# Two local transformers: the last turns of the software pipeline in orders of their own, and the last two feed-forwards in other PSUM banks

## The diff under test

The loop ends after its 48th turn. What the six turns after it did is written out, for each of PE, ACT, DVE and POOL, as one list named `finish`, in which the lags are counted from turn 48 (lag 1 is the last sequence, 47, and lag 2 the one before it) and the steps of different turns are interleaved; the steps are the same ones. In the last two sequences, the output projection and the feed-forward are written to the projections' banks, `pj[0]` and `pj[1]`, instead of `fb`, and wait for the last projection in place of the residual of the sequence before. All other places that read or write the feed-forward's bank use `feed_bank(e)` likewise. The lists below are cut to their ends (the POOL list is left out).

```diff
+OWN_BANKS = 2
...
-        def pipeline(eng, iteration, at_start=lambda n: None):
+        def pipeline(eng, iteration, at_start=lambda n: None, finish=None):
...
-            for n in range(SEQS + TAIL):
+            for n in range(SEQS if finish else SEQS + TAIL):
                 iteration(runner(n, n % 2))
                 at_start(n)
+            if finish:
+                finish(runner(SEQS, SEQS % 2))
...
+        def feed_bank(e):
+
+            return fb if e < SEQS - OWN_BANKS else pj[e % 2]
...
-                    pe.wait_ge(s["z_ready"], B + e)
+                    if e < SEQS - OWN_BANKS:
+                        pe.wait_ge(s["z_ready"], B + e)
+                    else:
+                        pe.wait_ge(s["rotated"], QK_UNITS * SEQS)
+                        pe.wait_ge(s["v_ready"], V_UNITS * SEQS)
...
-                        ins = nc.tensor.matmul(fb[own, 0:L], wo[:, j, own], oT[:, j, :], start=(j == 0), stop=(j == INNER // P - 1),
+                        ins = nc.tensor.matmul(feed_bank(e)[own, 0:L], wo[:, j, own], oT[:, j, :], start=(j == 0), stop=(j == INNER // P - 1),
...
-            pipeline(pe, iteration)
...
+            def finish(run):
+                run(out_project, 6, 1)
...
+                run(down, 4, 0)
+                run(score, 2, 3)
+                run(out_project, 3, 0)
+                run(out_project, 3, 1)
+                run(turn_qk, 1, 1)
+                run(turn_z, 3, 0)
+                run(turn_probs, 2, 1)
+                run(turn_z, 3, 1)
+                run(project_v, 1, 0)
+                run(score, 1, 0)
+                run(project_v, 1, 1)
+                run(weigh, 2, 0)
+                run(turn_x, 3, 0)
+                run(turn_probs, 2, 2)
+                run(turn_x, 3, 1)
+                run(project_v, 1, 2)
+                run(turn_qk, 1, 2)
+                run(weigh, 2, 1)
+                run(up, 3, 0)
+                run(turn_qk, 1, 3)
+                run(turn_probs, 2, 3)
+                run(weigh, 2, 2)
+                run(project_v, 1, 3)
+                run(up, 3, 1)
+                run(turn_probs, 1, 0)
+                run(score, 1, 1)
+                run(weigh, 2, 3)
+                run(score, 1, 2)
+                run(out_project, 2, 0)
+                run(out_project, 2, 1)
+                run(score, 1, 3)
+                run(up, 3, 2)
+                run(weigh, 1, 0)
+                run(turn_z, 2, 0)
+                run(turn_z, 2, 1)
+                run(turn_probs, 1, 1)
+                run(down, 3, 0)
+                run(turn_probs, 1, 2)
+                run(weigh, 1, 1)
+                run(turn_x, 2, 0)
+                run(turn_probs, 1, 3)
+                run(turn_x, 2, 1)
+                run(weigh, 1, 2)
+                run(up, 2, 0)
+                run(weigh, 1, 3)
+                run(out_project, 1, 0)
+                run(out_project, 1, 1)
+                run(up, 2, 1)
+                run(turn_z, 1, 0)
+                run(turn_z, 1, 1)
+                run(up, 2, 2)
+                run(turn_x, 1, 0)
+                run(turn_x, 1, 1)
+                run(down, 2, 0)
+                run(up, 1, 0)
+                run(up, 1, 1)
+                run(up, 1, 2)
+                run(down, 1, 0)
+
+            pipeline(pe, iteration, finish=finish)
...
-            pipeline(act, iteration)
...
+                run(copy_qk, 1, 4)
+                run(copy_probs, 2, 5)
+                run(copy_qk, 1, 5)
+                run(gelu, 3, 0)
+                run(copy_probs, 2, 6)
+                run(gelu, 3, 1)
+                run(copy_qk, 1, 6)
+                run(copy_probs, 2, 7)
+                run(copy_qk, 1, 7)
+                run(gelu, 3, 2)
+                run(copy_v, 1, 2)
+                run(copy_probs, 1, 0)
+                run(copy_probs, 1, 1)
+                run(copy_v, 1, 3)
+                run(exps, 1, 2)
+                run(exps, 1, 3)
+                run(exps, 1, 4)
+                run(exps, 1, 5)
+                run(exps, 1, 6)
+                run(exps, 1, 7)
+                run(copy_probs, 1, 2)
+                run(copy_probs, 1, 3)
+                run(scale_tokens, 2, 0)
+                run(copy_probs, 1, 4)
+                run(copy_probs, 1, 5)
+                run(copy_probs, 1, 6)
+                run(bias_xn, 2, 0)
+                run(copy_probs, 1, 7)
+                run(gelu, 2, 0)
+                run(gelu, 2, 1)
+                run(gelu, 2, 2)
+                run(scale_tokens, 1, 0)
+                run(bias_xn, 1, 0)
+                run(gelu, 1, 0)
+                run(gelu, 1, 1)
+                run(gelu, 1, 2)
+
+            pipeline(act, iteration, finish=finish)
...
+                run(recip, 2, 2)
+                run(rotate, 1, 7)
+                run(residual1, 3, 0)
+                run(stats, 3, 0)
+                run(aggregate, 3, 0)
+                run(recip, 2, 3)
+                run(maxima, 1, 0)
+                run(maxima, 1, 1)
+                run(copy_o, 2, 0)
+                run(recip, 1, 0)
+                run(copy_o, 2, 1)
+                run(copy_o, 2, 2)
+                run(maxima, 1, 2)
+                run(maxima, 1, 3)
+                run(copy_o, 2, 3)
+                run(maxima, 1, 4)
+                run(maxima, 1, 5)
+                run(recip, 1, 1)
+                run(gate, 3, 0)
+                run(maxima, 1, 6)
+                run(maxima, 1, 7)
+                run(residual1, 2, 0)
+                run(gate, 3, 1)
+                run(recip, 1, 2)
+                run(copy_o, 1, 0)
+                run(gate, 3, 2)
+                run(stats, 2, 0)
+                run(recip, 1, 3)
+                run(aggregate, 2, 0)
+                run(copy_o, 1, 1)
+                run(copy_o, 1, 2)
+                run(copy_o, 1, 3)
+                run(residual2, 3, 0)
+                run(residual1, 1, 0)
+                run(stats, 1, 0)
+                run(aggregate, 1, 0)
+                run(gate, 2, 0)
+                run(gate, 2, 1)
+                run(gate, 2, 2)
+                run(gate, 1, 0)
+                run(residual2, 2, 0)
+                run(gate, 1, 1)
+                run(gate, 1, 2)
+                run(residual2, 1, 0)
+
+            pipeline(dve, iteration, finish=finish)
```

More of the change, by code:

```diff
@@ L1207, in other_ropes @@
                     nc.gpsimd.tensor_scalar(cols[:, :, 7], cols[:, :, 7], -1.0, None, ALU.mult).then_inc(s["gain_ok"], 1)
-            pipeline(pool, iteration, other_ropes)
+            def finish(run):
+                run(add_parts, 4, 6)
+                run(root, 4, 0)
+                run(root, 4, 1)
+                run(root, 4, 2)
+                run(root, 4, 3)
+                run(root, 4, 4)
+                run(root, 4, 5)
+                run(root, 4, 6)
+                run(root, 4, 7)
+                run(root, 4, 8)
+                run(root, 4, 9)
+                run(root, 4, 10)
+                run(root, 4, 11)
+                run(root, 4, 12)
+                run(scale, 4, 2)
+                run(scale, 4, 3)
+                run(add_parts, 4, 7)
+                run(norm_p, 5, 2)
+                run(add_parts, 3, 0)
+                run(norm_p, 5, 3)
+                run(norm_p, 5, 4)
+                run(norm_p, 5, 5)
+                run(scale, 4, 6)
+                run(std, 6, 0)
+                run(add_parts, 3, 1)
+                run(norm_p, 5, 6)
+                run(add_parts, 3, 2)
+                run(scale, 4, 7)
+                run(norm_p, 5, 7)
+                run(add_parts, 3, 3)
+                run(add_parts, 3, 4)
+                run(norm_p, 4, 0)
+                run(add_parts, 3, 5)
+                run(norm_p, 4, 1)
+                run(add_parts, 3, 6)
+                run(add_parts, 3, 7)
+                run(root, 3, 0)
+                run(root, 3, 1)
+                run(root, 3, 2)
+                run(root, 3, 3)
+                run(root, 3, 4)
+                run(root, 3, 5)
+                run(root, 3, 6)
+                run(root, 3, 7)
+                run(root, 3, 8)
+                run(root, 3, 9)
+                run(root, 3, 10)
+                run(root, 3, 11)
+                run(root, 3, 12)
+                run(norm_p, 4, 2)
+                run(norm_p, 4, 3)
+                run(scale, 3, 2)
+                run(scale, 3, 3)
+                run(scale, 3, 6)
+                run(add_parts, 2, 0)
+                run(std, 5, 0)
+                run(norm_p, 4, 4)
+                run(norm_p, 4, 5)
+                run(add_parts, 2, 1)
+                run(scale, 3, 7)
+                run(norm_p, 4, 6)
+                run(add_parts, 2, 2)
+                run(add_parts, 2, 3)
+                run(norm_p, 4, 7)
+                run(norm_p, 3, 0)
+                run(norm_p, 3, 1)
+                run(add_parts, 2, 4)
+                run(add_parts, 2, 5)
+                run(add_parts, 2, 6)
+                run(root, 2, 0)
```

(300 more changed lines are left out.)

168 lines of the change are left out of this document (157 added, 11 removed).

## The program it belongs to

```python
for layer in range(6):
    q, k, v = split(shift_tokens(x) @ Wqkv[layer])
    q, k = rotary(l2norm(q) * qs), rotary(l2norm(k) * ksc)
    x = x + local_attention(q, k, v) @ Wo[layer]      # softmax over the window before and the own one
    hg = layernorm(x) @ W1[layer] + b1[layer]
    a, gate = split(hg)
    x = x + (a * gelu(gate)) @ W2[layer] + b2[layer]
```

## The kernel as it stood

| what | before |
|---|---|
| time, median of 3 | 4089.36 us |
| profiled execution: its own time / its span | 4093.68 / 4091.9 us |
| busy share PE, DVE, ACT, POOL | 92%, 87%, 81%, 75% |
| mean granted TensorE clock | 0.965 |
| step L1607 (residual after the feed-forward), last three of local1, start | 3666.61, 3686.78, 3709.01 us |
| the same step, spacing in the full turns (3454.5 us to 3639.53 us in six turns) | 30.8 us |

### One profiled run, no edit

One profiled execution on the slowest core, in us unless ns is written; L12 is line 12 of the kernel. 1 busy time (PEld: TensorE's weight loads), 2 busy tenths in 40 slices (PEclk: granted clock), 3 DMA queues, 4 the chain that ended last, 5 costly groups with the idle time before them and its releaser, 6 DMA issues. The chain is left out here.

```text
span 4091.9 us, 139809 instructions
## 1 busy us (share of the span) xinstructions
PE 3767.2 (92%) x51875; PEld 2247.0 (55%) x51875; DVE 3550.8 (87%) x11427; ACT 3327.1 (81%) x10473; POOL 3075.6 (75%) x4007
## 2 busy tenths in 40 slices
PE   6888889999999999999867999999999999996676
PEld 2333346666666666666553666666666666663464
DVE  7999989999999999999487999999999999975646
ACT  6888689999999999999515999999999999993122
POOL 3999788888888888888396888888888888762314
PEclk8999999999999999999898999999999999997887
DMA  1000111111112111111002111111111111110000
GB/s 30 1 1 1 48 25 34 44 34 39 44 28 54 31 36 49 26 36 34 12 1 64 26 36 46 29 50 35 31 48 35 44 31 39 31 26 3 6 3 11
DMA packets 78603, 122.65 MB, mean 30 GB/s; under 512 B 26024, under 2 KB 47204, under 8 KB 77924
## 3 DMA queue, kind: packets, MB, share of 16 engines
q1 hardware_dynamic: 77924, 113.71, 10.7%
HBM read 35.56 MB, written 1.05 MB: 9 GB/s over the span
## 5 line engine op out<-in xcount | busy, mean ns | idle before, releaser
L1131 POOL TENSOR_TENSOR local_qk<-local_qk,local_rb 128x512 f32<-128x512 f32 x768 | 973.2, 1278 | 88.5 <-DVE local_rb L1541 88.5
L1427 ACT ACTIVATE local_pr<-local_tb,local_nmax 128x96 f32<-128x96 f32 x3072 | 1010.5, 379 | 24.6 <-DVE local_nmax L1560 14.1
L1237 PE MATMUL local_pj<-local_wqkv,local_xs 128*64 128x512 f32 x3072 | 814.1, 609 | 21.5 <-DVE local_rb L1541 8.3
L1164 POOL TENSOR_TENSOR local_pr<-local_pr,local_rsum 128x384 f32<-128x384 f32 x768 | 623.0, 828 | 274.4 <-DVE local_rsum L1567 274.4
L1560 DVE CUSTOM_DVE_ANT_0 local_tb<-local_tb,local_mask,local_rinv 128x96 f32<-128x96 f32 x3072 | 772.6, 319 | 14.5 <-PE local_tb L1262 14.0
L1427 ACT ACTIVATION_READ_ACCUMULATOR local_pr<-local_tb,local_nmax 128x1 f32 x3072 | 753.1, 245 | 0.0
L1538 DVE TENSOR_TENSOR local_qk<-local_pj,local_rope 128x512 f32<-128x512 f32 x768 | 517.4, 674 | 113.7 <-ACT local_sq L1410 108.5
L1548 DVE TENSOR_REDUCE local_ss<-local_sq 128x8 f32<-128x512 f32 x768 | 521.8, 680 | 32.0 <-ACT local_sq L1410 32.0
L1410 ACT ACTIVATE local_sq<-local_pj 128x512 f32<-128x512 f32 x768 | 491.6, 640 | 55.6 <-PE local_pj L1237 55.3
L1541 DVE TENSOR_TENSOR local_rb<-local_pj,local_rope 128x512 f32<-128x512 f32 x768 | 523.0, 681 | 3.4 <-POOL local_qk L1131 3.4
L1286 PEld LDWEIGHTS local_ob<-local_prT,local_v 128*64 128x64 f32 x12288 | 413.9, 138 | 137.8 <-issue 55.4
(11 more groups left out here) (461 smaller groups left out, 7252.6 us busy)
## 6 DMA issues: line engine op xcount, KB each, us to landing
local_v<-local_v SPq DMA_DIRECT2D x288, 256.0 KB, 3.8
local_wqkv<-L_ffn_Wqkv_dram SPq DMA_DIRECT2D x72, 256.0 KB, 2.8
local_wo<-L_ffn_Wo_dram SPq DMA_DIRECT2D x12, 512.0 KB, 4.0
local_w<-L_ffn_W_dram SPq DMA_DIRECT2D x12, 341.0 KB, 2.9
mamba_parts<-mamba_in_low SPq DMA_DIRECT2D x24, 64.0 KB, 2.0
local_w<-L_ffn_W_dram SPq DMA_DIRECT2D x12, 128.0 KB
y_dram<-store_xtok SPq DMA_DIRECT2D x4, 256.0 KB, 2.8
local_oT<-rope_dram SPq DMA_DIRECT2D x2, 256.0 KB, 2.8
```

The lines of the kernel that those rows point to most:

```text
L1131: nc.gpsimd.tensor_tensor(qk[:, u, :], qk[:, u, :], rb[:, u % 2, :], ALU.add).then_inc(s["summed"], 1)
L1164: nc.gpsimd.tensor_tensor(at, at, view(rsum[:, k // 2, k % 2, 0:1], [[1, 4], [0, KW]]), ALU.mult).then_inc(s["weighted"], 1)
L1237: ins = nc.tensor.matmul(bank[own, :], xs[:, par, u // 4 * P + own.start:u // 4 * P + own.stop], wqkv[:, dep % 2, u % 4 * BANK:(u % 4 + 1) ...
L1427: ins = nc.scalar.activation(pr[:, (NU * c + k) % PR_RING, i, WIN:WIN + KW], scores[:, i * KW:(i + 1) * KW], ACT.Exp, scale=-1.0, bias=nma ...
```

## Measured

About level: a run takes 0.36% less time than it did.

| what | before | after |
|---|---|---|
| time, median of 6 | 4089.58 us (4086.76 to 4093.94) | 4073.12 us (4070.16 to 4082.70) |
| ratio | | 0.9964, 95% interval 0.9951 to 0.9976 |
| profiled execution: its own time / its span | 4093.68 / 4091.9 us | 4073.84 / 4072.1 us |
| mean granted TensorE clock | 0.965 | 0.967 |
| drain of local0 / local1 | 131.1 / 131.1 us | 120.1 / 118.6 us |

The median fell by 16.5 us (by the interval 10 to 20 us). The two profiled executions differ by 19.8 us, because the one of before lies 4.1 us above its own median.

The account below looks back on a forecast made before the run. The prediction took full engines until 3640 us, then a serial path through sequence 47's scores, last copy and feed-forward, as the bound. Two removed waits less interleaving cost give about 10 us per transformer: 4089.4 - 20 = 4069 us, range 4056 to 4081.

Parts of the forecast that it names:

- Until 3640 us the engines are full: Before the drain of local1: PE busy 34.7 of 35 us, ACT 32.8, so no order can gain much.
- The remaining scores of 47 no longer wait behind the third up part of 45: Local1's drain: scores freed from an up part whose gate came after 3.96 us of idling; gain 4 to 6 us.
- The last weighing of 47 no longer waits behind the down part of 46: Local1's drain: own banks shrink the 8.65 us gap between last copies to about 3; gain 5 to 6 us.
- The last feed-forward stays 21.8 us long: Last copy to last residual of local1: dependent steps at clock 0.76; interleaving with 46 may cost 1 or 2 us.
- About 10 us for each transformer, 20 together: Both waits less the interleaving cost give about 10 us; the other transformer has the same tail, together 20 us.
- the three terms: Per transformer: scores' wait 4 to 6 us, last weighing's wait 5 to 6, less 1 or 2 for interleaved feed-forwards.
- the first wait: Remaining scores of 47 standing behind the third up part of 45; removing it priced at 4 to 6 us.
- The strongest way to the other side: Reordered turns before 3640 us lose 15 us per transformer, ending about 4099 us; slower by over 0.2%: chance 0.04.

## Looking back

### Why the prediction was right, and where it was off

Times are told by the drain of a transformer: from the start of the residual after the feed-forward of sequence 42 to the end of that of sequence 47, the last. It took 131.1 us in both before, and 120.1 us (local0) and 118.6 us (local1) after. The last six turns of the old loop are turns 48 to 53.

**The main cause.** The change makes the last two feed-forwards of each transformer run side by side instead of one after the other, and lets the last weighing of sequence 47 go ahead of the down part of 46. Two things are needed together for this. With the banks alone, in the old order, nothing changed (4094.29 us against 4095.03). With the weighing moved ahead but one bank, the last copy came 4.7 us sooner and the output projection behind it still waited for the residual of 46; the drain was 3.8 us longer, of which 2.9 us is a lower clock in two of its steps. The whole new order with one bank was not run, and it could not end: it puts the output projection of 47, which then waits for the residual of 46, ahead of the down part of 46 in the list of the matrix engine (PE). With the banks and only the last two turns in the new order the kernel took 4074.21 us against 4095.03, and the drain was 121.6 and 120.6 us instead of 131.1. That is 9.5 and 10.4 us, out of the 11.0 and 12.5 us of the whole change.

**A part of it is TensorE's clock.** Before, the last feed-forward ran at 0.50 of the full clock: its up parts took 1.97 us each and its down part 2.83, against 1.08 and 1.52 at full clock. With nothing but small matmuls, whose result nobody reads, put ahead of PE's waits in the kernel before, the clock stayed at 1.00 there and the drain fell from 131.1 to 126.9 us in local0, from 131.1 to 128.5 us in local1. So 4.2 us is what the lower level cost where it was removed fully. The run with banks and the last two turns new was at full clock to its end in local1, at 120.6 us: of its 10.4 us, 4.2 is the clock and 6.2 the order and the banks. With turns 51 to 53 new and small matmuls too, the drain was 119.6 us, so order and banks are worth 7.3 us there, or an estimated 7.9 without the 0.6 us that two of the small matmuls seem to cost.

For the whole change this gives an estimate. In local1 its last copy came 98.6 us into the drain, and at full clock 18.4 us follow (the run with the last two turns new), together 117.0 us: 9.9 us less than the 126.9 us of the old order at full clock. The other 2.6 us of local1 and 1.1 of local0 are what is left of the clock's 4.2 us, since after the change the lower level still took 1.6 us at the down part of 46 and the up part behind it, and in local0 another 1.5 us at the down part of 45 (2.57 instead of 1.52 us) and the steps behind it.

That the last feed-forward ran mostly at full clock after the change is no sure effect of running two side by side: with turns 51 to 53 new they also ran side by side, and it was at 0.50 throughout, with a drain of 124.4 us.

The Trainium skill, "TensorE: Matmul & The Clock Gate", Part 1, What's actually happening, says that a hardware monitor sets the array's clock, 1.2 or 2.4 GHz, by how busy it has lately been. The traces agree: 1.97 us against 1.08 us for the same eight matmuls, and the full level where small matmuls filled the waits. The same page of the Trainium skill, A second HAM failure mode: psum-queue depth-cycling, tells of a kernel whose short idle times between groups of matmuls made the clock swing between its levels (HAM is that monitor). The run with turns 51 to 53 in the new order agrees in part: its clock fell to 0.50 after idle times of 1.28 us and less, and then stayed there for the last 15 us; with turns 52 and 53 new, the same idle times left it at 1.00 in local1.

**Point by point.**

- *Until 3640 us the engines are full, and no order can gain much there; nothing was put down for it.* Partly wrong. The old loop's turns 48 to 50 end there. With them in the old order and only turns 51 to 53 new, the last copy came 100.5 us into the drain, and 98.6 us in local1 with the whole change: their order is worth 1.9 us. The first maxima of sequence 47 (the vector engine's step on its scores) came 68.2 us into the drain instead of 70.6, and the residual of 43 1.6 us sooner. The new order of those turns is not what carries the change, though: the run without it (turns 52 and 53 alone) drained only 1.5 to 2.1 us longer than the whole, and its ratio of 0.9949 is not behind the 0.9964 of the whole (the intervals overlap).
- *The remaining scores of 47 no longer wait behind the third up part of 45: 4 to 6 us.* This step failed, in its cause and in what reaches the end. It was priced by 3.96 us of idling ahead of the gate, but that idle time is the vector engine's. The scores stood in PE's list, and there the up part and the idle time ahead of it take 1.08 and 0.24 us, 1.3 together. Timeline of PE before, the third up part of 45 and the scores of 47:

```profile
3660.82 1.08 PE L1350 MATMUL local_fb<-local_xn,local_w 128*64 128x256 f32 x8 [0.24 <-DVE local_g L1601]
3661.84 1.55 PE L1262 MATMUL local_tb<-local_kT,local_qT 64*64 64x96 f32 x64
```

  The second block of maxima of 47 did come 4.1 us sooner with the whole change (80.3 instead of 84.4 us into the drain). But with turns 51 to 53 new it came at 82.2 us, 2.2 us sooner, and that is all that the order of turn 51 gives, in which the old loop did both that up part and these scores. Of it 1.8 us reached the last copy (100.5 us, against 102.3 with turns 52 and 53 new). So this wait was worth at most 1.8 us at the last copy. And the run in which these maxima stayed at 84.4 us (turns 52 and 53 new) drained in 120.6 us, only 2.1 us more than the whole change's 118.6 in local1. From the last copy to the end the whole change takes 1.6 us more, 20.0 against 18.4 us, and 1.3 of that is the down part of 46, at 2.83 us against 1.52: the clock.
- *The last weighing of 47 no longer waits behind the down part of 46: the gap of 8.65 us between the last two copies shrinks to about 3, which gives 5 to 6 us.* Right, a little too careful: the gap became 2.02 us, a gain of 6.6. With banks and the last two turns new alone, the last copy came 7.0 us sooner (102.3 instead of 109.3 us).
- *The last feed-forward stays 21.8 us long and may cost 1 or 2 us more, interleaved with 46.* This step failed. The cost is there: at full clock the way from the last copy to the end took 17.5 us with the old order (small matmuls put in, local0) and 18.4 us with turns 52 and 53 new, 0.9 us more. But the prediction took the clock in this stretch as given and priced no change of it, though it had seen 0.76 for the last 35 us. After the change that way took 20.0 us, 1.8 less instead of 1 to 2 more.
- *About 10 us for each transformer, 20 together.* The middle of the three terms is 9 us rather than 10. The drains fell by 11.0 and 12.5 us, 23.5 together. In local1 the 12.5 us are 1.9 from the turns before 3640 us (put at nothing), 1.8 from turn 51 (the first wait, put at 4 to 6), 7.0 from the banks and the last two turns (put at 5 to 6) and 1.8 behind the last copy (put at 1 to 2 the other way). The misses go against each other. Of the 23.5 us, 3.7 were lost outside of the drains in the two traced executions, which no term named, and these two lie 3.3 us further apart than the medians, which fell by 16.5 us. That 20 us came so near is in part luck.
- *The strongest way to the other side: in-order lists lose 15 us in the full turns.* It did not happen: the residual of 43 comes 29.6 us into the drain after the change, 31.2 before.

**Where the rest of the 23.5 us went.** In the two traces local0 ends 10.3 us sooner (it began its drain 0.7 us later), but sequence 42 of local1 runs only 8.4 us sooner. Most of the difference is 2.05 us, lost in the dense attention between them, which the change does not touch. Its output projection on PE, before and then after:

```profile
2157.54 3.70 PE L1765 MATMUL dense_attn_bank<-dense_attn_yT,dense_attn_wT 128*128 128x512 f32 x8 [0.69 <-ACT dense_attn_yT L1791]
```

```profile
2147.17 5.75 PE L2428 MATMUL dense_attn_bank<-dense_attn_yT,dense_attn_wT 128*128 128x512 f32 x8 [0.69 <-ACT dense_attn_yT L2454]
```

Same wait before it, same eight matmuls, another clock: granted 0.99 in this stretch before and 0.64 after. Behind local1 another 1.1 us went: 20.9 us of lead at its last residual, 19.8 at the end. This leaves the 19.8 us between the two traced executions. Their distance to the medians' 16.5 us is within their interval and within the 4.1 us by which the profiled execution of before lies above its median. Whether the clock in dense attention falls in this way in most executions was not tried.

### What to carry to other kernels

When a software pipeline runs out, its last turns should not keep the order of a full turn: steps of the last element wait in in-order lists behind steps of the one before. A freed buffer and a new order are then one change. Here the bank alone gave nothing, one step moved ahead alone gave nothing either (ratio 1.0013, the drain 3.8 us longer), and both in the last two turns gave about 10 us of drain, of which 4.2 us was the clock.

Read the granted clock of a drain before pricing it. A serial tail in which TensorE works in short bursts may be running at half speed, as here at 0.50, and then overlap, or even a few matmuls that nobody reads (4.2 us here), can bring more than the waits suggest. Conversely, the order that put the last copy 1.8 us sooner lost 4.6 and 5.5 us behind it. And ask whose idle time a wait is: the idle time of one engine is not the price of a step that stands in another engine's list.

### What the runs showed of the hardware that was not expected

- The clock fell to 0.50 right behind waits of 1.28 and 0.66 us with turns 51 to 53 new and stayed there to the end, while with turns 52 and 53 new, where the same two waits are 1.27 and 0.67 us, it stayed at 1.00 (in local0 until the last down part). With the whole change, and the same two waits, it fell there too and was back at 1.00 for the second up part of 47 (1.08 us). The steps there are the same; in the drain they come 1.8 us later in the second run than in the first. The first drained in 124.4 us, the second in 120.6. What tells the three apart was not found.
- Adding matmuls made the kernel faster: 26 in each transformer, drain 131.1 to 126.9 us in local0, ratio 0.9984 (0.9974 to 0.9994).
- The half clock stretches the twelve matmuls of a down part from 1.52 to 2.83 us, the eight of an up part from 1.08 to 1.97 us, and leaves the waits of the other engines as they are (0.94, 1.18 and 1.03 us in both).
